# Ternary weight preparation, the first weight rounding and most weight loads moved from row 0's scans to ahead of them

**Trace summary.** The page is one execution under the profiler, slowest core; times in us unless marked ns, Lnnn a source line. Parts: engine busy times, 40 slices in busy tenths (PEclk is TensorE's granted clock), DMA queues, the critical chain, the costliest instruction groups (busy, mean ns, idle before and its releaser), DMA issues. The chain is left out here.

```text
span 883.4 us, 12572 instructions
## 1 busy us (share of the span) xinstructions
PE 719.2 (81%) x4116; PEld 602.6 (68%) x4116; DVE 708.4 (80%) x1092; ACT 629.6 (71%) x942; POOL 593.3 (67%) x374
## 2 busy tenths in 40 slices
PE   5464675679979996999789987999699968997976
PEld 5343463568857785778777876788577857786765
DVE  3579887899979999799989997999799997844231
ACT  4654756678788968897798779887888477526322
POOL 3378847876787869776978787877868567515412
PEclk9755856889979999899989998999899988999995
DMA  2441221111211111121111111121112111000000
GB/s 46 123 168 45 65 60 48 56 42 50 60 47 39 60 45 52 40 71 48 49 50 56 52 55 41 50 61 48 45 42 60 49 36 36 13 1 1 12 1 13
DMA packets 35186, 42.80 MB, mean 48 GB/s; under 512 B 7457, under 2 KB 17074, under 8 KB 35122
## 3 DMA queue, kind: packets, MB, share of 16 engines
q1 hardware_dynamic: 35122, 42.00, 15.9%
HBM read 39.63 MB, written 2.36 MB: 48 GB/s over the span
## 5 line engine op out<-in xcount | busy, mean ns | idle before, releaser
L382 POOL TENSOR_TENSOR inflow<-dtu,b_all 128x1024 f32<-128x1024 f32 x127 | 311.8, 2457 | 121.7 <-DVE state L926 96.2
L1219 PE MATMUL y_ps<-ident,state 128*128 128x128 f32 x1024 | 154.4, 301 | 30.1 <-DVE state L934 30.1
L934 DVE TENSOR_TENSOR state<-state,c_ps 128x1024 f32<-128x1024 f32 x128 | 155.6, 1216 | 25.4 <-PE c_ps L1210 22.2
L1219 PEld LDWEIGHTS y_ps<-ident,state 128*128 128x128 f32 x1024 | 136.1, 157 | 47.4 <-DVE state L934 36.3
L923 DVE TENSOR_TENSOR_SCAN state<-dA,inflow 128x512 f32<-128x512 f32 x128 | 155.7, 1216 | 9.6 <-ACT dA L701 7.9
L926 DVE TENSOR_TENSOR_SCAN state<-dA,inflow 128x512 f32<-128x512 f32 x128 | 153.2, 1197 | 0.0
L701 ACT ACTIVATE dA<-dt,decay_c 128x512 f32<-128x512 f32 x128 | 88.0, 687 | 58.5 <-DVE state L923 50.9
L1114 PE MATMUL work<-in_hi,wzh_hi 128*128 128x512 f32 x256 | 105.9, 414 | 5.6 <-POOL in_lo L537 5.4
L1116 PE MATMUL work<-in_lo,wzh_hi 128*128 128x512 f32 x256 | 101.1, 395 | 0.0
L1115 PE MATMUL work<-in_hi,wzh_lo 128*128 128x512 f32 x256 | 100.8, 394 | 0.0
L703 ACT ACTIVATE dA<-dt,decay_c 128x512 f32<-128x512 f32 x128 | 87.3, 682 | 17.0 <-DVE state L926 16.6
(11 more groups left out here) (163 smaller groups left out, 1582.7 us busy)
## 6 DMA issues: line engine op xcount, KB each, us to landing
b_all<-b_scratch SPq DMA_DIRECT2D x128, 256.0 KB, 3.1
x_tok<-in_x SPq DMA_DIRECT2D x8, 256.0 KB, 3.8
out_x<-x_tok SPq DMA_DIRECT2D x8, 256.0 KB, 3.7
wide<-in_Wz SPq DMA_DIRECT2D x1, 1024.0 KB, 8.0
wide<-in_Wh SPq DMA_DIRECT2D x1, 1024.0 KB, 10.2
skip_f<-in_W SPq DMA_DIRECT2D x2, 256.0 KB, 5.1
dtu<-in_W_in SPq DMA_DIRECT2D x1, 256.0 KB
b_scratch<-gated SPq DMA_DIRECT2D x8, 32.0 KB, 1.6
```

The lines of the kernel that those rows point to most:

```text
L382: eng.tensor_tensor(inflow[:, n % 2, :, :], dtu[:, :, :], b_all[:, n % RING, :].unsqueeze(1).broadcast_to([P, HALVES, SEQ]), ALU.mult).the ...
L934: dve.tensor_tensor(state[:, g % 3, :, :], state[:, g % 3, :, :], c_ps[:, :].unsqueeze(1).broadcast_to([P, HALVES, SEQ]), ALU.mult).then_i ...
L1219: last = pe.matmul(y_region(j, h), state[:, g % 3, h, cols(j)], ident[:, :], is_transpose=True, start=False, stop=(n == STATE - 1), skip_g ...
```

**Starting point.**

- time, median of 3: 886.41 us (883.97 to 886.82)
- profiled execution, its own time: 885.23 us
- its span: 883.4 us
- TensorE busy: 719.2 us (81%)
- VectorE busy: 708.4 us (80%)
- ScalarE busy: 629.6 us (71%)
- GpSimd busy: 593.3 us (67%)
- mean granted TensorE clock: 0.895 of full speed
- bytes moved by DMA: 42.80 MB

**Task.**

```python
# Mamba block, the scan
def step(hstate, inp):
    dt_s, B_s, C_s, u_s = inp
    dA = jnp.exp(dt_s[..., None] * A)
    hstate = dA * hstate + (dt_s * u_s)[..., None] * B_s[:, None, :]
    y = jnp.einsum('bdn,bn->bd', hstate, C_s)
    return (hstate, y)
...
# GRU block, the weights of its inputs (W1, W2) and of its gates (Wz, Wh)
x_in = jax.nn.silu(jnp.einsum('bsd,de->bse', x, W1) + b1)
x_skip = jax.nn.silu(jnp.einsum('bsd,de->bse', x, W2) + b2)
...
# feed-forward block, for w_up and w_down
def _ternary_linear(x, w):
    alpha = jnp.mean(jnp.abs(w))
    w_t = jnp.sign(w) * (jnp.abs(w) > 0.5 * alpha).astype(w.dtype)
    w_q = w + jax.lax.stop_gradient(w_t - w)
    d = x.shape[-1]
    rms = jnp.sqrt(jnp.sum(x * x, axis=-1, keepdims=True)) / jnp.sqrt(jnp.asarray(d, x.dtype))
    x_norm = x / (rms + EPS)
    return jnp.einsum('bsd,fd->bsf', x_norm, w_q)
...
x = x + mamba(_layernorm(x))
x = x + ffn(_layernorm(x), w_up, w_down)
x = x + gru(_layernorm(x))
x = x + ffn(_layernorm(x), w_up, w_down)
```

**Change tried.** The loads of the two feed-forward weights go ahead of that of row 1's x and get a semaphore of their own; those of the other weights up to Wz go ahead of the store of row 0's B and its first four loads back, and only that of Wh stays behind them. VectorE's absolute sums move from step 2 to -11, and the thresholds and both sign pairs from steps 4, 5 and 7 to -9.5. ScalarE's rounding of w12 moves from step 1 to -7, GpSimd's subtraction for it from step 2 to -6. TensorE's sum over partitions moves from 2.25 to -2, its two transposes from 10.75 and 9 to -0.25, with their PSUM banks exchanged, and ScalarE's copies of them from step 11 to -0.5. The wait for Wz and Wh goes from the rounding of w12 to that of each part of wzh.

```diff
--- before.py
+++ after.py
@@ -66,7 +66,7 @@
     "in_hi3": 28.75,
 }
 PE_AT = {
-    "c": 0, "acc": 1.25, "skip": 0.75, "abs": 2.25, "up_t": 10.75, "down_t": 9, "ht": -15.75, "xi0": -13.5,
+    "c": 0, "acc": 1.25, "skip": 0.75, "abs": -2, "up_t": -0.25, "down_t": -0.25, "ht": -15.75, "xi0": -13.5,
     "xi1": -15, "zin0": -6.5, "zin1": -10, "xdbl": -6.25, "dtp0": -3.75, "dtp1": -3.5, "gt0": 16.5, "gt1": 16.5,
     "mix_out": 17, "norm1": 19, "norm2": 26.75, "norm3": 38.75, "a.up0": 19.25, "a.up1": 19.5, "a.up2": 20.25,
     "a.up3": 21.5, "a.down": 22.5, "a.down+": 24.75, "a.sumsq": 23.75, "d.up0": 39.25, "d.up1": 39.5,
@@ -78,7 +78,7 @@
     "gt0": 0, "gt1": 1, "mix_out": 0, "h2": 1, "xi0": 0, "xi1": 1, "z3": 2, "norm1": 1, "abs": 2, "h3": 2,
     "a.up0": 2, "a.up1": 1, "a.up2": 0, "a.up3": 2, "out": 0, "a.down": 0, "zin0": 2, "zin1": 1, "norm3": 2,
     "a.sumsq": 1, "d.up0": 1, "d.up1": 2, "d.up2": 2, "d.up3": 1, "norm2": 1, "d.down": 0, "in0": 1, "in1": 2,
-    "in2": 1, "in3": 2, "in4": 1, "in5": 2, "in6": 0, "in7": 1, "up_t": 2, "down_t": 0, "xdbl": 1, "d.sumsq": 2,
+    "in2": 1, "in3": 2, "in4": 1, "in5": 2, "in6": 0, "in7": 1, "up_t": 0, "down_t": 2, "xdbl": 1, "d.sumsq": 2,
     "z0": 0, "dtp0": 1, "dtp1": 2, "h0": 1, "z1": 2, "h1": 2, "ht": 1, "z2": 0,
 }
 ONCE = ("abs", "up_t", "down_t")
@@ -299,6 +299,7 @@
         s_wxz, s_xdz = sem("zeros_ready"), sem("xd_zeroed")
         s_hi12, s_lo12, s_hizh, s_lozh = sem("hi12"), sem("lo12"), sem("hizh"), sem("lozh")
         s_bzh = sem("bzh_ready")
+        s_w_ff = sem("w_ff_loaded")
         s_abs, s_thr, s_below, s_sign = sem("abs_sums"), sem("thresholds"), sem("below_mask"), sem("signs")
 
         s_mstat, s_mmv, s_mvv, s_mroot = sem("m_stat_s"), sem("m_mv_s"), sem("m_vv_s"), sem("m_root_s")
@@ -386,7 +387,7 @@
         block = ctx.enter_context(nc.Block())
 
 
-        W_MIX, W_TAIL = 16 * (6 + 5 + 3), 16 * 10
+        W_MIX, W_TAIL = 16 * (6 + 5 + 3), 16 * 8
 
         @block.sync
         def _(sp):
@@ -432,13 +433,11 @@
                 sp.dma_start(wdt_f[low + STATE:low + STATE + RANK, :], W_dt).then_inc(s_w_mix, 16)
             sp.dma_start(wx_rep[:, :, B_AT:B_AT + STATE], wx[:, :, RANK:RANK + STATE]).then_inc(s_w_mix, 16)
             sp.dma_start(wdt_f[ONE_ROW:ONE_ROW + 1, :], b_dt.rearrange("(a n) -> a n", a=1)).then_inc(s_w_mix, 16)
+            for dst, src in ((up_raw.rearrange("p (k d) -> p k d", k=FB), w_up.rearrange("(k p) d -> p k d", p=P)),
+                             (down_raw, w_down)):
+                sp.dma_start(dst, src, allow_slow_non_contiguous=True).then_inc(s_w_ff, 16)
             load_x(1)
-            b_store(0)
-            for n in range(RING):
-                b_load(0, n)
-            for dst, src in ((up_raw.rearrange("p (k d) -> p k d", k=FB), w_up.rearrange("(k p) d -> p k d", p=P)),
-                             (down_raw, w_down),
-                             (w12_f[:, 0:FF], W1), (w12_f[:, FF:2 * FF], W2),
+            for dst, src in ((w12_f[:, 0:FF], W1), (w12_f[:, FF:2 * FF], W2),
                              (b1_c[:, :], b1.rearrange("(k p) -> p k", p=P)),
                              (b2_c[:, :], b2.rearrange("(k p) -> p k", p=P)),
                              (bz_c[:, :], bz.rearrange("(k p) -> p k", p=P)),
@@ -447,6 +446,9 @@
                              (bo_tok[:, :], bo.partition_broadcast(P))):
                 sp.dma_start(dst, src, allow_slow_non_contiguous=True).then_inc(s_w_tail, 16)
             sp.dma_start(wzh_f[:, :, 0:FF], Wz.rearrange("(k p) n -> p k n", p=P)).then_inc(s_w_zh, 16)
+            b_store(0)
+            for n in range(RING):
+                b_load(0, n)
             sp.dma_start(wzh_f[:, :, FF:2 * FF], Wh.rearrange("(k p) n -> p k n", p=P)).then_inc(s_w_zh, 16)
 
             for r in range(ROWS):
@@ -553,7 +555,7 @@
 
             pool.wait_ge(s_const, 3)
             for r, s in slots():
-                if (r, s) == (0, 2):
+                if (r, s) == (-1, 10):
                     split_w12()
                 if r == 0 and s in (4, 6, 8, 10):
                     split_wzh(int(s) // 2 - 2)
@@ -594,9 +596,9 @@
             def round_w12():
                 act.wait_ge(s_w_tail, W_TAIL)
                 act.activation(w12_hi[:, :], w12_f, ACT.Copy).then_inc(s_hi12, 1)
+
+            def round_wzh(k):
                 act.wait_ge(s_w_zh, 32)
-
-            def round_wzh(k):
                 act.activation(wzh_hi[:, k, :], wzh_f[:, k, :], ACT.Copy).then_inc(s_hizh, 1)
 
             def ternary():
@@ -770,11 +772,11 @@
                 act.activation(gate[:, j % 2, :], gate[:, j % 2, :], ACT.Copy, scale=0.5, bias=0.5).then_inc(s_gate1, 1)
 
             for r, s in slots():
-                if (r, s) == (0, 1):
+                if (r, s) == (-1, 9):
                     round_w12()
                 if r == 0 and s in (3, 5, 7, 9):
                     round_wzh(int(s) // 2 - 1)
-                if (r, s) == (0, 11):
+                if (r, s) == (-1, 15.5):
                     ternary()
                 for n in range(STATE):
                     for b in due(r, s, ACT_ON["decay"], n):
@@ -841,7 +843,7 @@
                 dve.tensor_scalar(decay_c[:, :, :], decay_c[:, :, :], -1.0, None, ALU.mult).then_inc(s_A, 1)
 
             def ternary_sums():
-                dve.wait_ge(s_w_tail, W_TAIL)
+                dve.wait_ge(s_w_ff, 32)
                 dve.tensor_reduce(abs_sum[:, 0:1], up_raw, AX_X, ALU.add, apply_absolute_value=True
                                   ).then_inc(s_abs, 1)
                 dve.tensor_reduce(abs_sum[:, 1:2], down_raw, AX_X, ALU.add, apply_absolute_value=True
@@ -1036,13 +1038,11 @@
             dve.wait_ge(s_eye, 2)
             dve.tensor_tensor(pick[:, :], ident[:, 0:STATE], ident[:, LOW:LOW + STATE], ALU.add).then_inc(s_pick, 1)
             for r, s in slots():
-                if (r, s) == (0, 2):
+                if (r, s) == (-1, 5):
                     ternary_sums()
-                if (r, s) == (0, 4):
+                if (r, s) == (-1, 6.5):
                     ternary_thresholds()
-                if (r, s) == (0, 5):
                     ternary_signs(0)
-                if (r, s) == (0, 7):
                     ternary_signs(1)
                 for n in range(STATE):
                     for b in due(r, s, DVE_ON["scan"], n):
@@ -1327,10 +1327,10 @@
                         mix_acc(b, n)
                 for b in due(r, s, PE_ON["skip"]):
                     mix_skip(b)
-                if r == 0 and due(r, s, PE_ON["abs"]):
+                if 0 in due(r, s, PE_ON["abs"]):
                     ternary_abs()
                 for p in ("up_t", "down_t"):
-                    if r == 0 and due(r, s, PE_ON[p]):
+                    if 0 in due(r, s, PE_ON[p]):
                         ternary_transposed(p)
                 for b in due(r, s, PE_ON["ht"]):
                     mix_ht(b)
```

**Predicted.** Row 0's sixteen scan steps were taken as bound by a chain through four engines, VectorE leading; -10 us removed, +2 taken back by GpSimd, +2 at the start made -6, so 880.4 us, range 875.5 to 885.5 us.

**Effect.** About level: a run takes 0.43% less time than it did.

| | before | after |
|---|---|---|
| time, median of 22 runs each | 886.14 us | 881.85 us |
| lowest and highest | 882.40 to 890.71 us | 878.69 to 886.90 us |
| profiled execution, its own time | 885.23 us | 884.58 us |
| its span | 883.4 us | 882.8 us |
| first scan of row 0 in it | 36.69 us | 39.23 us |

The ratio is 0.9957, with a 95% interval from 0.9939 to 0.9975: faster by 4.3 us, 0.43%.

The account below looks back on a forecast made before the run.

Parts of the forecast that it names:

- a gain there would reach the end whole: All rows: later rows follow from row 0's end, so time gained between VectorE's scans in row 0 reaches the end whole.
- the three terms of the sum: Whole kernel: -10 us removed from row 0, +2 us taken back by GpSimd, +2 us added ahead of the first scan.
- Removing the ternary work and the stall from row 0: Row 0, VectorE: sums and idle 3.4 us, thresholds about 1, first signs 4.3, second pair 1.3; together 10 us.
- 2.18 us for the stall: Row 0: VectorE's idle behind ScalarE, which waited to round w12 and then for the last weight load, goes away.
- the forecast's 3.4 us for sums and stall: Row 0, VectorE: two absolute sums, 0.68 us each, and 2.18 us of idle behind ScalarE go away.
- What GpSimd, nearly full in row 0, would take back: Row 0: GpSimd's inflows, convolution parts and splits keep their order and take back perhaps 2 us, leaving 8.
- The start, put at 1.5 to 2 us: Ahead of the first scan: moved work nearly fits idle time, but w12's split may stretch the second sign pair; 1.5 to 2 us.
- The way to a slower kernel that was named: Start, row 0, later rows: delays of 4, 5 and 2 us, ending at 887.5 us; slower had a chance of 0.09.

**Why the prediction was right.**

The forecast was 880.4 us, in a range from 875.5 to 885.5 us, and 881.85 us was measured (interval of the ratio 0.9939 to 0.9975). That the ternary work held up row 0 is shown. The step that a gain there would reach the end whole did not hold in one trace of two, and the three terms of the sum were each too small.

**The main cause.** The kernel is faster because the ternary sums, thresholds and signs no longer stand between VectorE's scans of row 0, where GpSimd's large operations stretched them. With that work moved ahead, and the other weight loads and the rounding and split of the weight w12 left as before, the kernel took 878.00 us (887.27 us before), and row 0, from its first scan to that of row 1, took 74.7 us instead of 82.1 us, with VectorE busy 9.05 us less in it, though ScalarE's stall behind the last weight load was still there. With only the loads and the preparation of w12 moved it took 884.71 us (ratio 0.9957 to 1.0008, so no change is not ruled out), and the scans of row 1 began 2.1 us earlier.

**Removing the ternary work and the stall from row 0, put at 10 us.** The sums were 1.3 us, thresholds about 1 us, signs 4.3 and 1.3 us, and VectorE's waits for ScalarE's decays fell from 3.6 to 1.7 us: 9.8 us. The forecast had 2.18 us for the stall. That wait went whole, but of the others for decays one fell from 1.39 to 1.01 us and a new one of 0.71 us came. (By its own terms, 0.68, 0.68 and 2.18 us, the forecast's 3.4 us for sums and stall should be 3.5.) Not in its sum were two LayerNorm operations of 128x4 elements that stood between the two pairs of signs. They met GpSimd's split and inflow and took 3.85 us; now 1.43 us, so 2.4 us more. That GpSimd's operation is what stretches VectorE's was tried by an edit at the new place only (below); for row 0 it rests on rows that lie side by side in time.

**What GpSimd, nearly full in row 0, would take back, put at 2 us.** VectorE now waits 2.6 us for inflows in row 0, where it waited for none. That GpSimd was busy all through the ten microseconds from 70 to 80 in the trace of before was the sign of it.

**The start, put at 1.5 to 2 us.** The work moved ahead of the scans was to fit in idle time, but for signs stretched by GpSimd. The first scan came 2.5 us later. GpSimd's split of w12 starts beside the second pair of signs, and the first half of that takes 2.62 us instead of 0.49 us. With the split made to wait for the signs, the first scan came 2.2 us earlier than with the change as it is, though in the whole time nothing of that was seen (879.86 us against 878.52 us). The direction and the cause were right, the size was 0.5 to 1 us too small. The Trainium skill, in "SBUF — State Buffer", section "Who interferes with whom", has VectorE's second pair of SBUF ports shared with GpSimd: a VectorE instruction in a two-port mode, or one with two inputs in SBUF against a GpSimd instruction that reads SBUF, contends for it, and whichever issues first holds it for its whole instruction while the other blocks. The 2.62 us, which end 0.28 us behind GpSimd's 2.34 us, agree with that, if this first half, with one such input, ran in a two-port mode. The 1.64 us of GpSimd's power operation, beside which the signs took their undisturbed 0.49 and 0.75 us (the second with two inputs in SBUF), do not, and the measurement decides.

**Sum at the first scan of row 1.** Forecast 6 us earlier; 6.85 and 7.25 us in two traces: -9.8 - 2.4 + 2.6 + 2.5 = -7.1 us.

**"A gain there should reach the end whole": the step that failed.** Later rows were to follow from row 0's end. In one trace of the changed kernel they did: the gain was 7.25 us at the first scan of row 1, 7.95 us at the last step of row 7, 7.5 us in the span (875.9 us against 883.4 us). In the other trace 2.54 us were left at the last step of row 7. Against the kernel before, row 1 lost 1.5 us, as a 128x4 operation of VectorE's met two inflows in a row and took 2.76 us instead of 0.32 us; rows 2 and 3 lost 0.6 us; rows 4 and 5 lost 3.2 us, where TensorE was granted the lower of its two clocks for longer (a mean of 0.93 of full speed over each row, against 0.96 before); row 6 won 1.7 us back and row 7 lost 0.8 us. These differ between executions of one and the same kernel. What sets them off is open. Over the 22 runs of the changed kernel the spans go with the mean granted clock: a median of 877.8 us in the seven at 0.898 or more, and 881.2 us in the ten at 0.891 or 0.893. Two measurements of the whole change gave gains of 4.3 and 8.75 us, and the runs do not settle how much of the 7 us arrives on average. The forecast gain of 6 us lies between them. That it comes so near is in part luck: at the first scan of row 1 terms of opposite sign, each too small, nearly made up for one another, and behind it the later rows took back part of a gain that was larger than forecast. The way to a slower kernel that was named, 4 us late at the start, 5 us back to GpSimd and 2 us to a meeting of operations in a later row, came in part: 2.5, 2.6 and, in one trace of two, 2.4 us.

**What to carry to other kernels.**

An operation that is cheap alone may cost several times as much beside a large operation of GpSimd (0.49 us became 2.62 us here), and its neighbours pay too: before moving one, list every row on that engine that is longer than its shortest twin, and charge the same at the new place. Holding GpSimd's operation back with a wait is cheap to try where it is not urgent, but what comes earlier may meet another limit, here TensorE at its lower clock. Where a change is worth 1% of the span, compare start times of the same step in two traces: at the first scan of row 1 they agreed within 0.4 us here, at the last step of row 7 they were 5.4 us apart.

**What the runs showed of the hardware.**

A VectorE operation that meets GpSimd does not always get in between two GpSimd operations that follow one another: a 128x4 operation was done only at the end of the second in one execution (2.76 us) and at the end of the first in another (0.38 us), with its start 0.06 us apart against theirs. Coming 1.94 and 1.95 us behind the start of the first it took 2.76 us; coming 1.98, 2.01 and 2.08 us behind it, 0.40, 0.38 and 0.32 us. That is no rule: a LayerNorm operation of 128x4 elements that came 0.92 us behind the start of a split, with an inflow behind that, took 1.47 us in the kernel before and 3.77 us in the one with only the loads and w12 moved.

Not every GpSimd operation stretches VectorE's. Beside a power operation on 128x8 elements (1.64 us) the signs took their undisturbed 0.49 and 0.75 us; beside a subtraction of 128x1024 elements (2.34 us) the same operation took 2.62 us.

In both traces of the changed kernel TensorE's granted clock falls to 0.5 of full speed in each of rows 2 to 7 at scan step 7 or 8 (and in some rows at another step too), but for how long differs between executions of one kernel: over steps 8 and 9 of row 4, 13.57 us in one and 15.78 us in the other, while the steps around them agreed within 0.05 us.
